# Adding two weight tiles of each attention group on GpSimd instead of VectorE

**Profile.** How to read it: one execution, slowest core, us unless ns; L and a number is a source line. 1 busy time by engine, 2 the same in 40 slices (tenths; PEclk the granted TensorE clock), 3 DMA queues, 4 the chain that set the end, 5 groups by cost and what they waited for, 6 DMA issues and landing times.

```text
span 2262.2 us, 38817 instructions; the slowest of 8 cores (2229.8 to 2262.2 us)
## 1 busy us (share of the span) xinstructions
PE 2205.7 (98%) x13940; PEld 1150.6 (51%) x13940; DVE 1382.4 (61%) x1736; ACT 834.7 (37%) x1200; POOL 39.5 (2%) x24
## 2 busy tenths in 40 slices
PE   5999999999999999998999999999999999999999
PEld 3445678686777768685333333333333333333334
DVE  5462155646555565636788888896777766764432
ACT  4321122222222222222666666655454544542211
POOL 1310000000000000000000000000000000000000
PEclk9887999999999999999999999999999999998889
DMA  5712100101000010002301020213102000332223
GB/s 170 241 38 66 47 24 6 41 9 34 6 29 20 11 38 11 24 1 75 103 10 48 10 85 15 66 30 88 47 24 66 15 10 6 79 104 79 80 90 120
DMA packets 96635, 116.88 MB, mean 52 GB/s; under 512 B 38208, under 2 KB 73152, under 8 KB 96448
## 3 DMA queue, kind: packets, MB, share of 16 engines
q1 hardware_dynamic: 93936, 104.96, 15.4%
q0 software_dynamic: 1360, 5.24, 0.8%
q10 hardware_dynamic: 1152, 4.19, 0.6%
HBM read 74.53 MB, written 39.85 MB: 51 GB/s over the span
## 4 chain that ended last, share of the span: by engine, by line
PE 89%; DVE 6%; issue 3%; DMA 1%; ACT 1%; DVEq 0%; ACTq 0%; SPq 0%
PE accp L743 20%; PE sc L727 6%; PE sc L729 5%; PE sc L731 5%; PE sc L578 4%; PE sc L579 4%; PE sc L580 4%; PE sc L635 2%; PE sc L637 2%; PE sc L636 2%; PE denp L764 2%; PE denp L765 2%; PE denp L766 2%; PE sc L659 2%; PE denp L786 2%
## 5 line engine op out<-in xcount | busy, mean ns | idle before, releaser
L1248 DVE TENSOR_TENSOR slotB<-slotB 128x1024 f32<-128x1024 f32 x448 | 548.7, 1225 | 124.0 <-ACT slotB L1508 86.3
L1508 ACT ACTIVATE slotB<-sc 128x1024 f32<-128x1024 f32 x512 | 486.4, 1026 | 301.1 <-PE sc L732 295.1
L745 PE MATMUL accp<-slotB 128*64 128x512 f32 x512 | 241.9, 611 | 0.0
L743 PE MATMUL accp<-slotB 128*64 128x512 f32 x512 | 241.9, 611 | 0.0
L745 PE MATMUL accp<-slotB,slotC 128*64 128x512 f32 x512 | 236.9, 601 | 0.0
L743 PE MATMUL accp<-slotB,slotC 128*64 128x512 f32 x512 | 236.8, 600 | 0.0
L727 PE MATMUL sc<-slotC 64*128 64x512 f16 x512 | 196.7, 384 | 4.9 <-DMA slotC<-qk_d 2.4
L728 PE MATMUL sc<-slotC 64*128 64x512 f16 x512 | 197.2, 385 | 0.0
L730 PE MATMUL sc<-slotC 64*128 64x512 f16 x512 | 195.3, 381 | 0.0
L732 PE MATMUL sc<-slotC 64*128 64x512 f16 x512 | 195.2, 381 | 0.0
L729 PE MATMUL sc<-slotC 64*128 64x512 f16 x512 | 195.1, 381 | 0.0
(11 more groups left out here) (225 smaller groups left out, 4657.2 us busy)
## 6 DMA issues: line engine op xcount, KB each, us to landing
qk_d<-slotB SPq DMA_DIRECT2D x80, 128.0 KB, 2.3
slotC<-qk_d SPq DMA_DIRECT2D x5, 2048.0 KB, 12.3
slotC<-x SPq DMA_DIRECT2D x16, 512.0 KB, 5.6
v_d<-slotB SPq DMA_DIRECT2D x32, 256.0 KB, 2.8
at_d<-slotB SPq DMA_DIRECT2D x64, 128.0 KB, 2.0
slotA<-x SPq DMA_DIRECT2D x16, 512.0 KB, 5.8
slotA<-at_d SPq DMA_DIRECT2D x16, 512.0 KB, 4.5
out<-slotA SPq DMA_DIRECT2D x16, 512.0 KB, 4.9
```

The lines of the kernel that those rows point to most:

```text
L743: pe.matmul(acc_b[0:64, :], v[:, o:o + 64], sig[i % 8][:, 0:512], start=(kt == 0), stop=(kt == NKT - 1))
L745: pe.matmul(acc_b[64:128, :], v[:, o + 64:o + 128], sig[i % 8][:, 512:1024], start=(kt == 0), stop=(kt == NKT - 1)).then_inc(av_done, 1)
L1248: dve.tensor_tensor(asum[n % 2], asum[n % 2], sig[i % 8], ALU.add).then_inc(asum_done, 1)
L1508: act.activation(sig[i % 8], ps[i % 3][:, :], AF.Sigmoid, scale=0.125).then_inc(sig_done, 1)
```

**Starting point.**

| | before |
|---|---|
| median of the runs | 2243.33 us |
| the profiled execution's own time | 2263.74 us |
| its span on the slowest core (core 0) | 2262.2 us |
| spans of the 8 cores | 2229.8 to 2262.2 us |
| TensorE busy | 2205.7 us (98%) |
| VectorE busy | 1382.4 us (61%) |
| ScalarE busy | 834.7 us (37%) |
| GpSimd busy | 39.5 us (2%) |
| TensorE in the chain that ended last | 89% |
| VectorE in that chain | 6% |

**Task.**

```python
q, k, v = (proj(Wq), proj(Wk), proj(Wv))        # 16 heads of 64
scores = jnp.einsum('bhqd,bhkd->bhqk', q, k) * SCALE
w = jax.nn.sigmoid(scores)
w = w / (w.sum(axis=-1, keepdims=True) + EPS)
out = jnp.einsum('bhqk,bhkd->bhqd', w, v)
return jnp.einsum('bsh,oh->bso', out, Wo)
```

**Patch.** GpSimd adds the weights of key tiles 2 and 3 of each group (counted from 0) into a buffer of its own, `psum`, which lies where coefficients of the stage before lay. VectorE leaves these two tiles out and adds `psum` to `asum` after its addition of tile 5, so that it has 14 additions in a group where it had 15. ScalarE, before it writes over the weights of tiles 2 and 3, waits for GpSimd's addition.

```diff
+        psum = cf[:, 512:1536]
...
         def sums_upto(i):
-            return (i // NKT) * 15 + max(i % NKT, 1)
+            return (i // NKT) * 14 + (1, 1, 1, 1, 2, 3, 5, 6, 7, 8, 9, 10, 11, 12, 13, 14)[i % NKT]
...
+            pool.wait_ge(abt_done, NF)
+            for n in range(NG):
+                i = n * NKT + 2
+                pool.wait_ge(sig_done, i + 2)
+                if n > 0:
+                    pool.wait_ge(asum_done, (n - 1) * 14 + 4)
+                pool.tensor_tensor(psum, sig[i % 8], sig[(i + 1) % 8], ALU.add).then_inc(psum_done, 1)
...
             def denominators(n):
-                pe.wait_ge(asum_done, 15 * (n + 1))
+                pe.wait_ge(asum_done, 14 * (n + 1))
...
             def sum_step(i):
                 kt, n = i % NKT, i // NKT
-                if kt == 0:
+                if kt in (0, 2, 3):
                     return
...
                 else:
-                    dve.wait_ge(asum_done, n * 15 + kt - 1)
+                    dve.wait_ge(asum_done, sums_upto(i) - 1 if kt != 6 else n * 14 + 4)
                     dve.tensor_tensor(asum[n % 2], asum[n % 2], sig[i % 8],
                                       ALU.add).then_inc(asum_done, 1)
+                if kt == 5:
+                    dve.wait_ge(asum_done, n * 14 + 3)
+                    dve.wait_ge(psum_done, n + 1)
+                    dve.tensor_tensor(asum[n % 2], asum[n % 2], psum, ALU.add).then_inc(asum_done, 1)
...
                 if i >= 8:
                     act.wait_ge(av_done, i - 7)
                     act.wait_ge(asum_done, sums_upto(i - 8))
+                    if (i - 8) % NKT in (2, 3):
+                        act.wait_ge(psum_done, (i - 8) // NKT + 1)
```

More of the change, by code:

```diff
@@ L178, in build_nc @@
         asum_done = sem("asum_done")
+        psum_done = sem("psum_done")
         raw_done = sem("raw_done")
```

**Outcome.** Slower: a run takes 1.5% more time than it did.

With the change the kernel is slower: 1.0149 times the time of before, with a 95% interval of 1.0108 to 1.0191 (10 runs of each). Six of its ten runs lie at 2278 to 2283 us, and four of the ten before at 2242 to 2243 us; between these two groups of runs lie about 38 us, or 1.7%, which the interval contains. The medians on record, 2282.91 and 2266.48 us, and to a smaller degree the ratio, lie closer together because in some executions of each kernel a part of the cores had a lower granted clock, and only the clearly slow ones are left out of the ratio.

What follows compares the result with a forecast made beforehand. The prediction took TensorE to bound the kernel in attention, with at most about 3 us plus some of 5.0 us to gain. Its sum was 2243 less 1, 2242 us, with a range from 2234 to 2253.

Steps and rivals of the forecast that it cites:

- None of these additions lies on TensorE's path.: Across the kernel, TensorE's only wait the sums could shorten is 5.0 us at the output product, in the last pair.
- VectorE has slack, 175.7 us busy of 200 at most, so even a standstill beside GpSimd fits.: Attention stretches: GpSimd halting VectorE for each whole addition adds 5.3 us per 200 us, 181 of 200 at worst; still fits.
- The change takes 39.2 us from VectorE.: In 32 groups, one VectorE addition of 1.225 us each goes away, 39.2 us in all; GpSimd gets 75.3 us.
- The strongest way to a slower kernel: GpSimd's long addition delays VectorE's sum, ScalarE's sigmoids await buffers, TensorE loses 1.5 us in 32 groups: 2290 us; chance 4%.
- The weight buffers are safe: A buffer is needed again eight tiles later, some 20 us; GpSimd's sum is done some 3 us after its second weight.

**Why the prediction was wrong.**

Forecast were 2242 us, no change, with a range to 2253 us; measured were 1.0149 times the time of before (1.0108 to 1.0191), about 38 us more between the fastest runs of each.

The main cause: in the first four pairs of heads TensorE waits some 1.5 us per group for VectorE's last sum, which it needs for the denominators, and has the next scores, which VectorE needs in turn, queued behind that wait. Groups (counted from 1) stand 28.21 us apart where they stood 26.50, which is 27.4 us from group 2 to group 17. With TensorE's denominators moved behind the scores of tiles 3 to 5 in these pairs, and ScalarE's copy of them behind the sigmoids of these tiles, and everything else of the change kept, groups stood 26.50 us apart again and the kernel took 1.003 times the time of before (0.9972 to 1.0088). With the copy alone moved they stayed 28.21 us apart.

- *"None of these additions lies on TensorE's path."* This is the step that failed. It was read from the absence of a wait of the denominators. But no wait is not the same as room. In the timeline of the kernel before, the denominators begin 0.88 us after the end of the last sum in most groups of the first four pairs; where they wait for it they begin 0.22 us after it. So the last sum came only 0.66 us before it would have been waited for.
- *VectorE has slack, 175.7 us busy of 200 at most, so even a standstill beside GpSimd fits.* The busy share was right, the use of it wrong. In the first four pairs VectorE's idle time lies in one place of each group, while it waits for the sigmoid of tile 3 (of tile 4 after the change). These hang on the scores, which stand behind the denominators, which hang on VectorE's own last sum. That idle time is a part of the ring and cannot take up work that comes behind it. The prediction also took 4.7 groups for every 200 us, where at 26.50 us a group the busiest stretch holds 7.5, and some 20 us until a weight buffer is needed again, where eight tiles of such a group are 13 us.
- *The change takes 39.2 us from VectorE.* The count was right and the time was not: one addition per group met GpSimd's and took 2.57 us instead of 1.23, 43 us in all, so VectorE's busy time went from 1382.4 to 1386.5 us. The size of a possible standstill had been put at 2.35 us per group; 1.34 us came. The sum went wrong in holding it against a share of 200 us instead of against 0.66 us.
- *The place of what was saved* was not weighed at all. The addition of tile 2 that fell away had stood ahead of VectorE's idle time, where it cost nothing. Inside the ring there are three additions ahead of the normalisation as before (tiles 4 and 5 and the new sum, instead of 3, 4 and 5), but they start one sigmoid later, 0.95 us. Without any addition on GpSimd the kernel was still slower, 1.0068 times (1.0021 to 1.0115), with groups 26.81 us apart. Per group: 0.95 us later start + 1.34 us stretch - 0.66 us to spare = 1.63 us, against 1.71 measured.
- *The strongest way to a slower kernel*, 1.5 us per group through a sum that comes late, had the right size for a group. It named the wrong link: not ScalarE's wait for weight buffers, which was 43.8 us in the change and still 40.4 us when the loss was gone, but TensorE's wait for the last sum. And it would have held for 32 groups; the first four pairs lost it, and the next three nothing. There TensorE also makes projections, groups are mostly 37.07 us apart both before and after, and in one of them the last sum of the kernel before ended 3.78 us before the denominators began.
- *The weight buffers are safe* held in the sense that matters. ScalarE's waits for a sum grew from 6.0 to 43.8 us, but groups stood 26.50 us apart with 40.4 us of them, and 27.86 us apart with 2.4 us of them, in the kernel before with GpSimd's additions beside all of VectorE's.

About 10 us of the loss lie in the last pair and the output tiles behind it (292.7 us before, 302.4 after). The first spacing of this pair grew from 28.36 to 30.32 us on core 5, with a wait of 1.49 us for the last sum, which is the same ring. TensorE's wait there for VectorE's additions into the output tiles grew by 4.5 us on the same core (8.9 to 13.4), and a wait of 2.2 us for a load of the attention's output is new. Without any addition on GpSimd this part took 297.9 us, with GpSimd's additions beside all of VectorE's 301.1. How the rest divides stays open. With tiles 6 and 7 given to GpSimd instead of 2 and 3, this part took 285.1 us, at a granted clock of 1.00 where it was 0.99 before, TensorE's wait for the additions into the output tiles was 3.2 us (core 3), and the kernel took 0.999 times the time of before (0.9929 to 1.0052).

**What to carry to other kernels.**

An engine that is never seen waiting may be a fraction of a microsecond from waiting; before work is moved on another engine, compare the end of its last result with the start of what uses it, in each stage by itself, and follow whether the next input of that engine stands behind this use in the same queue. If it does, there is a ring, and only work inside it counts: taking an operation out ahead of the ring's wait gains nothing, and starting later behind it costs in full. A helper engine is free only if what it runs beside does not exclude it; the same addition of GpSimd cost VectorE 1.97, 1.34 or 0.6 us per group, by what stood beside it.

**What the runs showed of the hardware that was not expected.**

- VectorE's addition with two SBUF inputs and GpSimd's addition from SBUF did not overlap: with VectorE first, GpSimd's took 3.40 us instead of 2.35 and three additions of VectorE 5.85 us instead of 3.88; with GpSimd first, VectorE's took 2.57 us instead of 1.23, and GpSimd's its usual 2.36. VectorE's reciprocal, with one input, ran its 3.35 us beside GpSimd unchanged.
- In TensorE's queue a wait of 1.48 us for the denominators' input held back the scores behind it, although the sigmoids that free their output buffers had ended 1.8 us before it began (1267.60 against 1269.41); 16 waits for that input took 25.4 us.
